# Two products of a score tile ahead of the next unit's first maxima round

**Trace summary.** One profiled execution on the slowest core, in us unless ns is written; L12 is line 12 of the kernel. 1 busy time (PEld: TensorE's weight loads), 2 busy tenths in 40 slices (PEclk: granted clock), 3 DMA queues, 4 the chain that ended last, 5 costly groups with the idle time before them and its releaser, 6 DMA issues.

```text
span 382.4 us, 8502 instructions
## 1 busy us (share of the span) xinstructions
PE 362.2 (95%) x2828; PEld 267.6 (70%) x2828; DVE 296.6 (78%) x795; ACT 246.2 (64%) x467; POOL 226.7 (59%) x369
## 2 busy tenths in 40 slices
PE   1898899999999999999999999999999999999996
PEld 0496677777777777777777777777777776654774
DVE  4937778777788888878888888788888886776974
ACT  1722767666666666666666666666666667865770
POOL 4010768777666666666666666666666667731541
PEclk9965999999999999999999999999999999999999
DMA  7200000001000000010000000120000000300001
GB/s 222 89 2 0 0 2 3 1 2 57 27 3 2 2 2 3 0 55 27 0 0 0 0 0 1 53 82 0 0 0 0 0 2 2 110 1 2 28 27 55
DMA packets 11290, 8.23 MB, mean 22 GB/s; under 512 B 1506, under 2 KB 9860, under 8 KB 11268
## 3 DMA queue, kind: packets, MB, share of 16 engines
q1 hardware_dynamic: 11124, 7.88, 6.7%
q10 hardware_dynamic: 144, 0.07, 0.1%
HBM read 4.54 MB, written 1.05 MB: 15 GB/s over the span
## 4 chain that ended last, share of the span: by engine, by line
PE 88%; POOL 3%; DVE 3%; issue 2%; DMA 1%; ACT 1%; SPq 0%; DVEq 0%; POOLq 0%
PE st L800 20%; PE st L824 17%; PE by L773 6%; PE bq L779 6%; PE st L788 6%; PE by L832 5%; PE by L810 4%; PE by L831 3%; PE st L973 3%; PE be L816 3%; PE st L979 2%; PE st L974 2%; PE be L810 2%; DMA yT<-in_L_attn_x_dram 1%; PE st L760 1%
## 5 line engine op out<-in xcount | busy, mean ns | idle before, releaser
L436 ACT ACTIVATE PR<-st 128x512 f32<-128x512 f32 (+1 forms) x192 | 87.2, 530 | 38.7 <-PE st L800 38.7
L313 POOL TENSOR_SCALAR_AFFINE_SELECT PR<-PR 128x256 f32<-128x256 f32 x128 | 49.6, 410 | 87.9 <-ACT PR L436 87.9
L824 PE MATMUL st<-PR,VS 128*64 128x256 f32 (+3 forms) x512 | 74.5, 432 | 0.0
L824 PEld LDWEIGHTS st<-PR,VS 128*64 128x64 f32 x512 | 38.4, 137 | 44.2 <-issue 34.8
L317 POOL TENSOR_TENSOR PS<-PR 128x384 f32<-128x384 f32 x64 | 64.4, 1006 | 5.3
L630 DVE TENSOR_TENSOR scratch<-by,rden 128x512 f32<-128x512 f32 x32 | 22.1, 692 | 43.5 <-ACT rden L445 43.5
L323 POOL TENSOR_TENSOR PS<-PS,PR 128x256 f32<-128x256 f32 x64 | 46.9, 733 | 5.0
L800 PE MATMUL st<-QH,KH 64*128 64x512 f32 (+3 forms) x256 | 46.6, 337 | 0.1
L800 PE MATMUL st<-QL,KH 64*128 64x512 f32 (+3 forms) x256 | 44.3, 320 | 0.0
L800 PE MATMUL st<-QH,KL 64*128 64x512 f32 (+3 forms) x256 | 44.2, 320 | 0.0
L800 PE MATMUL st<-mrow,minus 64*128 64x512 f32 (+3 forms) x256 | 44.1, 319 | 0.0
(11 more groups left out here) (237 smaller groups left out, 858.7 us busy)
## 6 DMA issues: line engine op xcount, KB each, us to landing
w_qk<-w_later SPq DMA_DIRECT2D x3, 512.0 KB, 3.1
yT<-in_L_attn_x_dram SPq DMA_DIRECT2D x4, 256.0 KB, 3.9
yT<-in_L_attn_w_kv_up_dram SPq DMA_DIRECT2D x4, 256.0 KB, 6.8
w_v<-w_later SPq DMA_DIRECT2D x3, 256.0 KB, 2.5
yT<-in_L_attn_w_q_dram SPq DMA_DIRECT2D x1, 512.0 KB, 7.2
w_later<-in_L_attn_w_out_dram SPq DMA_DIRECT2D x1, 512.0 KB
PR<-in_L_attn_x_dram SPq DMA_DIRECT2D x2, 256.0 KB, 3.1
VS<-in_L_attn_x_dram SPq DMA_DIRECT2D x2, 256.0 KB, 4.1
```

The costliest lines, as they stand in the source:

```text
L313: nc.gpsimd.affine_select(out=blocks, in_=blocks, compare_op=ALU.is_ge, fill=0.0, base=0, pattern=[[0, 2], [1, P]], channel_multiplier=-1) ...
L436: nc.scalar.activation(PR[i][h][:, c0:c0 + w], st[h][bank_n][:, 0:w], ACT.Exp).then_inc(a_e, 1)
L824: last = mm(bl[h * DH:(h + 1) * DH, P * j:T], VS[s][:, j, i * P + h * DH:i * P + (h + 1) * DH], PR[i][h][:, c0:c0 + w], start=j == 0, stop ...
```

**Starting point.**

| what | value |
|---|---|
| time, median of 3 runs | 381.96 us (381.4 to 383.12) |
| the profiled execution: its own time, its span | 384.27 us, 382.4 us |
| TensorE matmul busy | 362.2 us, 95% of the span |
| VectorE, ScalarE, GpSimd busy | 296.6, 246.2, 226.7 us |
| TensorE on the chain of waits that ended last | 88% of the span |
| weight loads of L810 that waited for ScalarE's KH copy (L419), whole span | 8.9 us in 31 times |
| VectorE's first maxima (bank by) that waited for TensorE's round 0 (bd, L810), 60 to 330 us | 3.4 us in 22 times |
| mean granted TensorE clock, share of full speed | 0.981 |

**Reference program.**

```python
xn = _layernorm(x)                                    # x: (4, 512, 128) f32
latent_kv = xn @ w_kv_down
kv = latent_kv @ w_kv_up
k, v = kv[..., :HD], kv[..., HD:]                     # 16 heads of 64
q = xn @ w_q
att = einsum('bqhd,bkhd->bhqk', q, k) * HEAD_SIZE ** -0.5
att = where(causal, att, -inf)
att = softmax(att)
y = einsum('bhqk,bkhd->bqhd', att, v)
x + y @ w_out + ffn(xn)                               # ffn: top-1 of 8 experts, gelu
```

**Change tried.**

`score_tile` takes a list of its products. Score tile 0 of unit u now begins the step with its first two products; then follow maxima round 0 of unit u+1 and the other two products.

```diff
-            def score_tile(i, j, bank_n, c0, signal):
+            def score_tile(i, j, bank_n, c0, signal, products=range(4)):
                 w = T - P * j
                 k = slice(j * P, (j + 1) * P)
-                for n, (left, right) in enumerate(((KH[i], QH[i]), (KH[i], QL[i]), (KL[i], QH[i]), (minus, mrow))):
+                for n in products:
+                    left, right = ((KH[i], QH[i]), (KH[i], QL[i]), (KL[i], QH[i]), (minus, mrow))[n]
...
+                pe.wait_ge(v_k, u + 1)
+                if prev:
+                    pe.wait_ge(a_e, 6 * u)
+                score_tile(i, 0, 0, 0, False, products=(0, 1))
                 if more:
                     pe.wait_ge(a_k, u + 2)
                     pe.wait_ge(v_q, u + 2)
                     max_round(1 - i, 0)
                 pe.wait_ge(a_m, u + 1)
-                pe.wait_ge(v_k, u + 1)
-                if prev:
-                    pe.wait_ge(a_e, 6 * u)
-                score_tile(i, 0, 0, 0, True)
+                score_tile(i, 0, 0, 0, True, products=(2, 3))
                 if more:
                     pe.wait_ge(v_k, u + 2)
                     max_round(1 - i, 1)
```

**Forecast.** The prediction took TensorE, busy 95% of the span, to set the pace. A gain of 0.03 to 0.10 us a step, times 31, is 0.9 to 3.1 us; taking 1.2 us gave 380.8 us, between 377.8 and 384.2 us.

**Effect.** New time over old: 1.010, so slower.

The changed kernel took 386.82 us (median of 6 runs, 384.9 to 387.83) against 382.82 us for the kernel before (6 runs, 381.4 to 383.18): a ratio of 1.010, with a 95% interval of 1.0062 to 1.0137. It is slower by about 1%, beyond the range that was predicted.

A forecast was written before the change was run, and what follows sets the result against it.

The forecast's parts named there:

- TensorE's hole at the step's start: Round 0's wait for the KH copy, 0.28 us a step, 8.9 us in 31 times; claimed to move to round 2.
- VectorE's chain: VectorE's maxima from round 0 to round 2, claimed to move by 0.18 us, be's last read at 157.78 instead of 157.60.
- The release latency: At round 2, TensorE's matmul was claimed to start 0.20 us after the start of VectorE's read it waits for.
- the delay of round 0: At the step's start, two product pairs take 0.46 us, 0.28 fills the hole, so round 0 starts 0.18 us later.
- the prediction's bound of 373 us: Whole kernel, if nothing else gave way: each step loses the 0.28 us hole, giving about 373 us.
- Round 0 did finish sooner: At round 0, without the hole before it, the finish was claimed to come up to 0.07 us sooner.
- a new restart at round 2: At round 2, a restart that may eat part of the 0.03 to 0.10 us gain per step; no separate size given.
- The prediction's low case: Per step, the hole moves to round 2, which begins at 157.98 instead of 158.01: a gain of 0.03 us.
- The prediction's slow case: At round 2, a release costing 0.1 us more than in step 0; each step grows about 0.1 us, 385 us.

**Why the prediction was wrong.**

**The cause of the outcome.** In each step TensorE makes scores for the next unit's row maxima in rounds 0 to 2, VectorE reduces them one after the other, and round 2 may begin only after VectorE's last read of the banks that it overwrites. The two products push round 0, and with it VectorE's whole chain of maxima, so late that round 2 waits for that chain. Before, round 2 began 0.41 us after the start of that read and was not held by it; in the changed kernel it begins 0.19 us after, having waited from 158.60 to 158.81 us in the step that was read. A loop of one step, round 0 to maxima to round 2 to projections to round 0, now sets the pace: 9.41 us a step instead of 9.27, 4.0 us in all (386.82 against 382.82 us). Two runs show it by the dose. With one product ahead of round 0 the wait is gone, a step took 9.18 us and the kernel 379.23 us, ratio to the kernel before 0.9894 (0.9853 to 0.9935). With three a step took 9.64 us, one product's 0.23 us more than with two, and the kernel 393.14 us, ratio 1.0264 (1.0189 to 1.0339). A third run took one maxima out of the chain in the changed kernel: the wait at round 2 went, a step took 9.21 us and the kernel 4.2 us less, though the same move made the kernel before about 2 us slower.

**The mechanism was right, a size in it was not.** The prediction said that TensorE's hole at the step's start, its wait for the copy of the keys (KH), would move to round 2, and that VectorE's chain would move with round 0. It does. The release latency of 0.20 us from the start of the read, taken from step 0, measured 0.19 us.

**The term that failed** is the delay of round 0: "2 x 0.23 = 0.46 us ..., of which 0.28 fills the hole, so round 0 starts 0.18 us later". It took the whole idle time ahead of round 0 for a wait, and priced the products as in a full stream. Round 0 starts 0.39 us later against the last projection matmul: 0.78 us behind it instead of 0.39. The products begin 0.21 us after that matmul's start instead of 0.12, and the first pair takes 0.34 us instead of 0.23. These 0.20 us are the price of going from matmuls on all 128 rows to matmuls on two groups of 64 rows. In the kernel before, part of the price lay inside the wait for KH, so half of the 0.28 us hole was never there to be filled: the same passage would have taken 0.55 us (0.21 + 0.34) without any wait, and took 0.39 + 0.30 = 0.69 us with it. The wait was worth 0.14 us a step, not 0.28. Hence the prediction's bound of 373 us, for the case that nothing else gave way, was far too low as well: 31 x 0.14 = 4.3 us could be had. The kernel with one product, which no longer waits at either place, was 4.1 us faster than the kernel before beside it (379.23 against 383.30 us); by the steps of the traces it had 31 x 0.09 = 2.8 us of that, since the way from round 2 to the denominators grew (below).

It could have been read before. In the last step there is no next unit and no round 0, so the score tile follows the value projection without a wait for KH. TensorE's timeline of the kernel before, there:

```profile
319.86 0.19 PEld L788 LDWEIGHTS st<-w_v,xl 128*128 128x128 f32 x1
319.98 0.28 PE L788 MATMUL st<-w_v,xl 128*128 128x256 f32 x1
320.19 0.50 PE L800 MATMUL st<-QH,KH 64*128 64x512 f32 x2
320.52 0.40 PE L800 MATMUL st<-QL,KH 64*128 64x512 f32 x2
```

The same distances, 0.21 and 0.33 us. The weight loads stand idle there from 319.86 + 0.19 = 320.05 to 320.19, for 0.14 us, though nothing is waited for: half of the 0.28 us that the trace put down to KH. That the semaphore waits are not what costs was shown by moving them away from the products, which left both distances unchanged (385.32 us, ratio 1.0091). That the passage costs was shown by making one more of it, with its way back, in each step of the kernel with one product, which took 11.1 us more (390.31 against 379.23 us) for the same matmuls. The Trainium skill, "TensorEngine Tiling (Array Packing)", section "Tiling Modes", says that changing the tiling mode drains TensorE; the 0.21 us to the first start, where a stream has 0.12, are in keeping with that, but no run here shows a drain by itself.

**Two smaller terms.** Round 0 did finish sooner, by 0.10 us (0.69 to 0.59 us until VectorE starts) where up to 0.07 was allowed: the first pair after the passage is slow, and that is now a product. The prediction also feared "a new restart at round 2". From round 2 to the denominators it takes 0.32 us instead of 0.25 in the steps that were read; but with one product ahead, where round 2 waited for nothing, it took 0.29 us, so most of this is not the wait, and its cause stays open. The prediction's low case was a gain of 0.03 us a step. Corrected by + 0.21 for the start of round 0 (0.39 instead of 0.18), - 0.10 for its finish, - 0.01 for the release and + 0.07 behind round 2, it gives a loss of 0.14 us, which is what the steps show.

**The range.** The prediction's slow case was a release of round 2 that costs 0.1 us more, given as 385 us, outside its own upper bound of 384.2 us. By its own sum a step would grow by 0.1 - 0.03 = 0.07 us, 2.2 us in all, which is about that bound. The slow side thus rested on a doubt about one latency, which came out right, while the largest unknown, how much of the hole was a wait, had been given no doubt at all.

**What to carry to other kernels.**

A hole ahead of an instruction is worth only what the instruction would not have cost anyway: before filling it, look in the same trace for a place where the same passage happens with nothing to wait for, and take the difference. When work goes in front of an instruction that feeds another engine, follow that engine to the next point where the first one waits for it; the slack there (here 0.41 - 0.19 = 0.22 us) shrinks by the time that filling the hole saves the first engine (0.14 us), so only 0.08 us fit in front beyond the hole's 0.14 before the wait begins. One product of 0.23 us just fitted, two did not. And try the smaller dose: one product was 1% faster than the kernel before, two were 1% slower.

**What the runs showed of the hardware.**

- TensorE pays about 0.20 us when it goes from 128-row matmuls to pairs on two groups of 64 rows: 0.09 us more to the first start and 0.11 us in the first pair, in the kernels with one and with two products and, within 0.01 us, in the last step of the kernel before. A passage into 64 rows and back, added to every step, cost 0.36 us by the times (11.1 us in 31 steps) and 0.39 us by the steps of the traces (9.57 against 9.18 us).
- In the changed kernel the loads of the first product's weights begin with its matmuls, at 155.43 us, while inside the stream they run ahead (those of the maxima product of tile 0, `st<-mrow,minus`, begin at 156.23, its matmuls at 156.46). That is what one sees of such a passage; whether the late load is its cause or goes along with it was not tried.
- Where TensorE waits for VectorE's read, its matmul starts 0.19 us after the start of the read in the changed kernel (158.62 to 158.81) and 0.20 us with three products ahead (151.78 to 151.98), as in step 0 of the kernel before.
- Work moved from ahead of a wait to behind it can cost by itself, though the amount is the same: a 128-wide maxima pair moved past the wait for ScalarE's exponentials made the kernel before slower, ratio 1.0056 (1.0014 to 1.0097), and the pair behind that wait starts 0.19 us after the one ahead of it instead of 0.11.
